# Expert sums added inside the next attention block, with its first mask loaded ahead of the fixed rows

### What is the reference?

```python
# L1, its end: a mixture of 8 experts (two per token) and a shared one
hn = rmsnorm(h, norm3_w)
x = h + moe_ffn(hn, gate_w, exp_w1, exp_w2, sh_w1, sh_w2)    # sh + sum over experts of gate * expert
# L2, its start: masked self attention, every batch
Q, K, V = x @ wq + bq, x @ wk + bk, x @ wv + bv
scores = jnp.einsum('bhqd,bhkd->bhqk', Q, K) / 4.0
scores = jnp.where(mask[:, None, :, :] == 0, -1e20, scores)  # mask: 4 x 512 x 512 int32
x = _ln(x + jnp.einsum('bhqk,bhkd->bhqd', softmax(scores), V) @ wo + bo, ln1_g, ln1_b)
```

### What does the change do?

The loads of the sums move from the end of `moe` into the attention block behind it. There they land in `probT`, which is not yet in use, and each batch is added by VectorE: batch 0 first of all, batches 1 to 3 after the copy of the first x transposed, ahead of the low parts of Q and K. In SyncE's order the sum of batch 0 and both halves of the first mask (the second half into `oT`, by a semaphore of its own) come ahead of the fixed rows, and the sums of batches 1 to 3 between the first and the second transfer of the fixed rows. The first use of `probT` waits for the additions, and that of `oT` for the conversion of the mask.

```diff
@@ attention_block @@
+        routed = stages[0] == "a4"
...
-            if kind == "maskld":
+            if kind == "maskld" and not (routed and j == base and n == 1):
                 c_mask.mark(j, n)
...
+        def sums(b):
+            return probT[:, :, :, :].rearrange("p a g n -> p (a g n)")[:, b * QT * D:(b + 1) * QT * D]\
+                .rearrange("p (q d) -> p q d", q=QT)
+
+        early = oT[:, :, :].rearrange("p g n -> p (g n)")[:, 0:2 * S].bitcast(I32).rearrange("p (q n) -> p q n", q=2)
+
+        def mask_half(j, n):
+            return early if routed and j == base and n == 1 else maski
@@ sync @@
+            def mask_load(j, n):
+                _, b, a, _ = stage_of(j)
+                sp.dma_start(mask_half(j, n)[:, :, :], io[f"mask{a.mask}"][b:b + 1, n * 2 * P:(n + 1) * 2 * P, :]
+                             .rearrange("o (q p) n -> p (o q) n", p=P))\
+                    .then_inc(c_early if routed and j == base and n == 1 else c_mask.sem, 16)
+
+            def sum_load(b):
+                sp.dma_start(sums(b), total[b * QT * P:(b + 1) * QT * P, :].rearrange("(q p) d -> p q d", p=P))\
+                    .then_inc(m_sum[b], 16)
...
+            if routed:
+                sum_load(0)
+                for n in range(2):
+                    mask_load(base, n)
             sp.wait_ge(c_fixed, number + 1)
             sp.dma_start(stacks[ROW_HIGH:P:4, :, :, :].rearrange("p g a n -> p (g a) n").bitcast(F32),
                          same(fixed[0:32, 0, :], 2 * GS)).then_inc(c_static, 16)
+            if routed:
+                for b in range(1, B):
+                    sum_load(b)
             sp.wait_ge(c_static, 48 * number + 16)
...
                 if kind == "maskld":
-                    _, b, a, _ = stage_of(j)
+                    if routed and j == base:
+                        continue
...
-                    sp.dma_start(maski[:, :, :], ...).then_inc(c_mask.sem, 16)
+                    mask_load(j, n)
@@ gpsimd @@
                 if kind == "maskcv":
-                    pool.wait_ge(*c_mask.at(j, n))
+                    if routed and j == base and n == 1:
+                        pool.wait_ge(c_early, 16)
+                    else:
+                        pool.wait_ge(*c_mask.at(j, n))
...
-                    pool.tensor_scalar(maskb[:, j % 2, 2 * n:2 * n + 2, :], maski[:, :, :], 0.0, BIG, ...)
+                    pool.tensor_scalar(maskb[:, j % 2, 2 * n:2 * n + 2, :], mask_half(j, n)[:, :, :], 0.0, BIG, ...)
@@ scalar @@
                     act.wait_ge(*c_st.at(j, n))
+                    if routed and j == 4 * base and n == 0:
+                        act.wait_ge(m_x, B)
...
                     act.wait_ge(*c_pv.at(j, QT - 1))
+                    if routed and j == 4 * base:
+                        act.wait_ge(*c_maskb.at(base, 1))
@@ vector @@
+            def add_sums(b):
+                dve.wait_ge(m_sum[b], 16)
+                dve.tensor_tensor(X[:, b * QT:(b + 1) * QT, :], X[:, b * QT:(b + 1) * QT, :], sums(b), ALU.add)\
+                    .then_inc(m_x, 1)
+
+            if routed:
+                add_sums(0)
             dve.memset(mx[:, :, :, :].bitcast(F32), 0.0)
...
                         dve.tensor_copy(xT[:, 1, :], bank("x", j, 1)[:, :]).then_inc(c_rD.sem, 1)
+                    if routed and j == base:
+                        for n in range(1, B):
+                            add_sums(n)
@@ routed_block, sync and vector @@
             sp.wait_ge(m_scatter, 32 * TILES)
-            for b in range(B):
-                sp.dma_start(xs(b), total[b * QT * P:(b + 1) * QT * P, :].rearrange("(q p) d -> p q d", p=P))\
-                    .then_inc(m_sum[b], 16)
...
-            for b in range(B):
-                dve.wait_ge(m_sum[b], 16)
-                dve.tensor_tensor(X[:, b * QT:(b + 1) * QT, :], X[:, b * QT:(b + 1) * QT, :], xs(b), ALU.add)\
-                    .then_inc(m_x, 1)
```

More of the change, by code:

```diff
@@ L308, in build @@
     c_maskb = tally("c_maskb")
+    c_early = sem("c_early")
     c_swap = tally("c_swap", 16)
@@ L683, in _ @@
                         sp.wait_ge(*c_ring.at("c", j - 1, 1))
-                    sp.dma_start(maski[:, :, :], io[f"mask{a.mask}"][b:b + 1, n * 2 * P:(n + 1) * 2 * P, :]
-                                 .rearrange("o (q p) n -> p (o q) n", p=P)).then_inc(c_mask.sem, 16)
+                    mask_load(j, n)
                 if kind == "mT" and n == QT - 1:
@@ L808, in _ @@
                 if kind == "maskcv":
-                    pool.wait_ge(*c_mask.at(j, n))
+                    if routed and j == base and n == 1:
+                        pool.wait_ge(c_early, 16)
+                    else:
+                        pool.wait_ge(*c_mask.at(j, n))
                     pool.wait_ge(*c_rD.at("S", 4 * (j - 2) + 3, halves - 1, 1))
-                    pool.tensor_scalar(maskb[:, j % 2, 2 * n:2 * n + 2, :], maski[:, :, :], 0.0, BIG, ALU.is_equal, ALU.mult)\
+                    pool.tensor_scalar(maskb[:, j % 2, 2 * n:2 * n + 2, :], mask_half(j, n)[:, :, :], 0.0, BIG, ALU.is_equal, ALU.mult)\
                         .then_inc(c_maskb.sem, 1)
```

### Where does the old version spend its time?

How to read it: one execution, slowest core, us unless ns; L and a number is a source line. 1 busy time by engine, 2 the same in 40 slices (tenths; PEclk the granted TensorE clock), 3 DMA queues, 4 the chain that set the end, 5 groups by cost and what they waited for, 6 DMA issues and landing times. The chain is left out here.

```text
span 2824.8 us, 44338 instructions
## 1 busy us (share of the span) xinstructions
PE 2533.6 (90%) x16014; PEld 1392.6 (49%) x16014; DVE 1782.3 (63%) x4360; ACT 1399.3 (50%) x1921; POOL 745.5 (26%) x889
## 2 busy tenths in 40 slices
PE   5998988988999999997999994899999999784986
PEld 2444433333344444445999993344344433473553
DVE  2666677677677777763567772677777777343554
ACT  1544454544555555564368782355555555431332
POOL 3233334432311111101036652111122221123022
PEclk7999999989999999997999997799999999897999
DMA  6122212112233223210047784232322221002331
GB/s 173 48 48 68 55 44 74 40 51 51 51 92 106 62 74 92 72 37 30 31 153 218 222 220 95 63 85 58 112 58 77 81 69 32 1 1 37 95 89 43
DMA packets 102795, 219.70 MB, mean 78 GB/s; under 512 B 19138, under 2 KB 35394, under 8 KB 101298
## 3 DMA queue, kind: packets, MB, share of 16 engines
q1 hardware_dynamic: 93746, 204.81, 26.5%
q0 software_dynamic: 8832, 12.06, 2.4%
HBM read 100.34 MB, written 12.58 MB: 40 GB/s over the span
## 5 line engine op out<-in xcount | busy, mean ns | idle before, releaser
L1038 ACT ACTIVATE probT_a<-scores 128x1024 f32<-128x1024 f32 (+3 forms) x832 | 786.0, 950 | 719.6 <-PE scores L871 435.6
L1137 DVE CUSTOM_DVE_ANT_0 ring<-ring,maskb_a 128x512 f32<-128x512 f32 x1024 | 681.4, 719 | 181.0 <-PE ring L889 152.3
L889 PE MATMUL ring<-stacks_a 64*128 64x512 f32 (+7 forms) x1664 | 466.4, 413 | 72.5 <-DVE negm_a L1135 20.0
L910 PE MATMUL outputs<-probT_a,V_a 128*32 128x512 f32 (+6 forms) x3328 | 450.1, 585 | 18.8 <-ACT probT_a L1038 9.6
L1135 DVE TENSOR_REDUCE negm_a<-ring 128x1 f32<-128x512 f32 (+3 forms) x640 | 331.2, 564 | 166.5 <-PE ring L895 117.2
L850 PE MATMUL scores<-stacks_a 64*128 64x512 f32 (+7 forms) x1664 | 415.1, 478 | 0.0
L850 PEld LDWEIGHTS scores<-stacks_a 64*128 64x128 f32 (+1 forms) x1664 | 165.5, 187 | 437.4 <-issue 344.9
L889 PEld LDWEIGHTS ring<-stacks_a 64*128 64x128 f32 (+1 forms) x1664 | 236.0, 192 | 191.8 <-DVE negm_a L1137 75.9
L1181 DVE SCALAR_TENSOR_TENSOR parts_a<-ring,wcol,parts_a 128x512 fp32r<-128x512 f32 x112 | 84.1, 751 | 236.9 <-ACT parts_a L1085 236.9
L811 POOL TENSOR_SCALAR maskb_a<-ints_a 128x1024 bf16<-128x1024 int32 x32 | 116.4, 3639 | 394.6 <-DMA ints_a<-in_mask 348.0
L821 POOL TENSOR_TENSOR ve<-mv,epsilon 128x1 f32<-128x1 f32 x96 | 18.2, 189 | 756.4 <-DVE mv L1111 756.4
(11 more groups left out here) (229 smaller groups left out, 3732.6 us busy)
## 6 DMA issues: line engine op xcount, KB each, us to landing
stacks_a<-parts_a SPq DMA_DIRECT2D x672, 128.0 KB
raw<-in_moew SPq DMA_DIRECT2D x92, 512.0 KB, 4.2
ints_a<-in_mask SPq DMA_DIRECT2D x32, 512.0 KB, 3.3
swapped_a<-maskT_a SPq DMA_DIRECT2D x32, 256.0 KB, 3.6
wt<-in_w SPq DMA_DIRECT2D x7, 1024.0 KB, 4.8
kvT_a<-in_ctxT SPq DMA_DIRECT2D x12, 512.0 KB, 3.3
wrow<-in_row SPq DMA_DIRECT2D x7, 512.0 KB, 6.2
stacks_a<-narrow_a SPq DMA_DIRECT2D x224, 8.0 KB
```

Source lines behind the costliest of these rows:

```text
L889: last = pe.matmul(bank("S", j, n, e)[:, 0:w], Q[rows, g, qt * P:(qt + 1) * P], K[rows, g, 0:w], start=True, stop=not a.causal)
L910: last = pe.matmul(OB[x * slot:(x + 1) * slot, q0:S], V[:, m % 2, kb, c:c + slot], probT[:, kb % 2, x, q0:S], start=(kb == 0), stop=(kb == ...
L1038: act.activation(probT[:, kb % 2, 2 * p:2 * p + 2, q0:S], scores_bank(j, n)[:, :, q0:S], ACT.Exp, bias=0.0, scale=-1.0).then_inc(c_exp.sem, 1)
L1137: least = dve.tensor_tensor_reduce(sc, sc, maskb[:, m % 2, qt, :], 1.0, BIG * 2, ALU.add, ALU.min, out)
```

### How long did it take before?

| What | Value |
| --- | --- |
| time, median of 3 | 2829.58 us |
| time of the profiled execution, and its span | 2826.65 us, 2824.8 us |
| TensorE busy | 2533.6 us (90%) |
| VectorE busy | 1782.3 us (63%) |
| ScalarE busy | 1399.3 us (50%) |
| GpSimd busy | 745.5 us (26%) |
| granted TensorE clock, mean | 0.94 |
| conversion of half a mask (L811) | 32 times, 3639 ns each |
| load of half a mask (512 KB) | 32 times, 3.3 us to landing |

### What was expected?

Waits on transfers, not compute, were taken to bound the seam: losing the mask's wait gains 8 to 9 us, while most of the earlier start is paid back as queueing, giving 2820.5 us, range 2814 to 2827.5.

### Did it help?

New time over old: 0.9960, so close to no change.

The changed kernel took 2816.91 us (median of 18 runs, 2810.93 to 2826.38), the kernel before 2829.23 us in runs beside it (18 runs, 2816.01 to 2836.11). The ratio is 0.9960, 95% interval 0.9948 to 0.9971: of 2829.23 us that is 11.3 us less, 8.2 to 14.7.

The account below looks back on a forecast made before the run.

Parts of the forecast that it names:

- early start: Seam: with the sums moved, the block can begin at about 1724.1, 11.1 us earlier.
- queueing: Fixed rows: three 512 KB transfers ahead and three behind, about 2.5 us each, six costing 15 us.
- the mask's part: Before the first reduction: the last 7.5 us of VectorE's wait for the mask's second half are gone.
- transfers that overlap better: Loads of sums, masks and fixed rows: if not one after the other, up to 13 us gained; no separate chance.
- the mask's wait goes: First reduction: both mask halves converted by about 1741, so the last 7.5 us of waiting vanish.
- the block starts when the scatters have landed: Start of the attention block: it can begin at about 1724.1, 11.1 us earlier.
- the early start is paid back as queueing: Block start to first stack: queueing puts the fixed rows' end near 1753, the stack about 1 us earlier than before.
- the small second part: Second transfer of the fixed rows: about 3 us, ending near 1753.
- a tie with the fixed rows: Before the first stack: low parts of Q and K near 1752.7, after the last addition; fixed rows near 1753.

### Why was the prediction right, and where two of its steps missed?

**The main cause.** Two waits between the last scatter and the first masked reduction became shorter. That stretch, the seam between the two blocks, went from 48.4 us to 37.5 us, 10.9 us less, while the times show 11.3 us (8.2 to 14.7). One wait is the fetch and addition of the sums ahead of the block, which became 7.4 us shorter; the other is that for the second half of the mask behind the first scores, which became 6.6 us shorter. Between them the first stack of Q and K was issued 3.6 us later in the block and its way to the first scores was 0.5 us shorter. Each part was also run alone: with the mask's loads moved and the sums left in place the kernel took 7.1 us less (3.4 to 10.8), with the sums moved and the mask left in place 5.4 us less (1.4 to 9.6). In their traces the seam is 8.1 us (1.6 of it sums that landed sooner in that execution, so the mask itself is worth 6.5 us) and 6.9 us shorter. The two together give 2.5 us less than 6.5 and 6.9 us: with both, the first stack is held 3.6 us, where it was 0.5 and 1.6 us alone, and the sums alone already shorten the mask's wait by 1.2 us, which can go only once.

**Forecast and outcome.** The forecast was 2820.5 us, 8 to 9 us less, in a range of 2814 to 2827.5; measured was 2816.91 us. The side and the range held, and the gain was some 3 us larger than forecast. The forecast's sum for the seam was 11.1 us from an early start, less 10.1 us of queueing, and 7 us from the mask: 8.0 us. The trace has 7.4 less 3.6, and 0.5 and 6.6: 10.9 us. So the mask's part held; the early start was put 3.7 us too high and what is paid back 6.5 us too high. That these two misses offset each other in part is luck. The forecast had named the outcome of transfers that overlap better, up to 13 us, only as an alternative, and it is the one that came nearer to what happened inside the block.

**Held: the mask's wait goes.** The forecast was that both halves are converted by about 1741 and the last 7.5 us of waiting vanish. The second conversion ended at 1740.0, and the reduction now starts 0.93 us behind the first scores instead of 7.55 us. The date itself was near by luck: counted from the start of the block the forecast had 16.9 us and it took 12.7 us. Nothing hung on it, as the first scores came only at 1756.1.

**Missed: the block starts when the scatters have landed.** The forecast had the block begin at 1724.1 in the times of the kernel before, 4.1 us after the start of the last scatter and 11.1 us earlier than it did; it began 7.8 us after it, at 1727.3 in its own trace. SyncE saw the scatters land at 1723.3 and was ready to meet the others at 1723.5, but GpSimd's drain at the end of its block ran for 9.20 us and ended at 1727.1. It had run as long before, unseen, under 11 us of loads and additions. With only the sums moved, and with the additions moved further back, the block again began 0.24 us after the end of this drain; no run leaves the drain out. Of the 11.1 us set free 7.4 arrived; a wait that nobody had paid for took the other 3.7. The Trainium skill, PSUM — Partial Sum Buffer, "Engine vs sequencer instructions", says that a drain waits until its engine is fully idle. The trace agrees in that the drain outlasts the last scatter's 1.55 us of issue; what GpSimd still does up to 6.0 us after that issue ended (1721.1 to 1727.1) no run here shows.

**Missed: the early start is paid back as queueing.** The forecast charged 2.5 us for each of six transfers of 512 KB, and had the first stack 28.9 us after the start of the block (1724.1 to 1753). It was 22.4 us. The first part of the fixed rows took 12.88 us to the next issue, against 11.74 us by itself, with three transfers ahead of it. The charge came from dividing 9.9 us, for four sums, by four, although 4.0 us of it pass before the first sum is added; by the spacing, 2.0 us, six would still be charged 12 us. What was mis-sized above all is the overlap: the fixed rows alone keep the DMA engines busy at a low rate, which the windows of the kernel before show (window, length, busy time of PE, PEld, DVE, ACT and POOL, granted clock, DMA share, GB/s):

```profile
1736.20:1748.00 11.80, 10.39 (x21) 4.46 (x19) 2.94 (x4) 3.15 (x5) 3.85 (x3) 0.73 0.73 89
```

and the same view of the kernel after, over sums, masks and fixed rows together:

```profile
1727.30:1741.70 14.40, 8.27 (x19) 4.41 (x20) 2.19 (x3) 1.97 (x3) 12.12 (x6) 0.61 0.85 228
```

The rate rises from 89 to 228 GB/s while the first part of the fixed rows takes 1.1 us longer. The forecast's 3 us for the small second part erred the other way: from its issue to that of the first stack it took 6.1 us before, and 5.8 us when nothing but the fixed rows held the stack. Queueing did fall on the sums behind them: the three were issued from 1729.6 on and the first was added only at 1743.8, 2.1 us after the first part of the fixed rows was in. The Trainium skill, DMA: Bandwidth & Descriptors, "Queues, rings and completion order", says that each DMA engine takes the descriptors of a queue in their order; this order of landing agrees with it.

**What was really paid back.** The first stack came 3.6 us later in the block than before. VectorE caused most of that: it waits for the last sum and adds it (to 1748.4) before it makes the low parts that the stack copies. With the three additions behind the low parts the stack was issued 2.6 us sooner and the first masked reduction came 2.4 us sooner; 1.1 us was left, the cost of the moved transfers to the fixed rows. The 2.6 us come from queueing too, but of the sums: VectorE stood 8.6 us for the sum of batch 1, which had landed only behind the fixed rows, and everything behind it in VectorE's order stood with it. The forecast had named this wait (low parts near 1752.7) as a tie with the fixed rows (1753); it came at 1749.7 and was the one that ended last.

### What carries over to other kernels?

- When loads and additions move across the meeting of two blocks, the block starts at the next engine in line, not at the moment the data is there. Look for whoever arrives last once the moved work is gone, a drain behind an indirect DMA included: here it took back 3.7 us of 11.1.
- Before a queued transfer is charged in full, see at what rate the transfers beside it run. Here the fixed rows moved at 89 GB/s by themselves, and six transfers of 512 KB issued around them delayed them by 1.1 us, where 15 us had been charged. And on the engine that receives moved work, put it behind what feeds the next transfer: three additions of 1.23 us, and the wait for their data, held a stack for 2.6 us (read from one trace; the time of that kernel, run once, can't show it).

### What did the runs show that was not expected?

- GpSimd's drain behind two last indirect scatters ends 7.6 us after the start of the last one and 3.8 us after its rows had landed; in all five traces the drain is 9.15 to 9.38 us long, with the same two scatters.
- A transfer that fills 1 MB of fixed rows runs at 89 GB/s with the DMA engines 73% busy, and lost only 1.1 us to three transfers of 512 KB issued right ahead of it and three right behind it.
- After the seam the traces part by one or two microseconds more. TensorE's granted clock changes there several times between its two levels, 1.2 and 2.4 GHz, before it stays at the higher one. From the first masked reduction to the 33rd it was 38.2 us before, 38.4 us after, 36.7 us with the mask alone, 37.2 us with the sums alone and 37.1 us with the additions moved back. The granted clock in the 45 us from the first reduction was 0.65 of full speed before and after, and 0.67 with the mask alone (before, then the mask alone):

```profile
1768.40:1813.40 45.00, 39.63 (x119) 18.26 (x119) 29.76 (x85) 9.82 (x13) 0.02 (x1) 0.65 0.20 47
```

```profile
1763.60:1808.60 45.00, 39.96 (x129) 18.87 (x128) 30.41 (x88) 10.17 (x14) 0.00 (x0) 0.67 0.29 72
```

A single trace is therefore read up to the first reduction; what follows adds a microsecond or more to either side. Of the 14.3 us between the two spans, 0.5 lie before the last scatter, 10.9 in the seam and 2.9 behind it.
